# The third sum's bias from VectorE, ten gathered tiles in it, and 39 tiles of counts

## The diff under test

`GATHERED` goes from (22, 18, 9) to (22, 18, 10). The third sum then has 39 dense tiles, in nine blocks of four and one of three, and ten gathered ones, 200 gathers. The first sum builds 39 tiles of counts in place of 40, at the same number of steps. The bias of the third sum was a matmul of one row (`m.b3`) with one row (`root`) in each block and each gathered tile; it is now one VectorE operation on each block and each turned tile, `root * b3 + sum`, written into `agg` in place of the root row that it read. ScalarE's scaled Relu, which read PSUM before, follows it in place on `agg`. VectorE takes the marks of the gathered rows and the biases in one order, by the list of steps. The bias as a column is made once, ahead of the sum, by a transpose. The load of `root_row` into a buffer of the third sum is gone.

```diff
@@ -37,7 +37,7 @@
 ROW_STEP = 4
 GROUP_CHUNKS = 4
 ROW_GROUPS = 4
-GATHERED = (22, 18, 9)
+GATHERED = (22, 18, 10)
 LEAD = 16
 LEAD_WEIGHT = 2
 TURN_LAG = 2
@@ -81,7 +81,7 @@
     GROUP = 2 * CHUNK_RING
     groups = m.chunks // GROUP
     Q, T, B = BLOCK_TILES, max(m.tiles, BLOCK_TILES * GROUP_TILES), BLOCK_TILES * GROUP_TILES
-    assert B == m.tiles - min(GATHERED)
+    assert B >= m.tiles - min(GATHERED)
     n_main = m.full_tiles * P
     with Stage(nc) as ctx:
         pads_zero = ctx.sem("pads_zero")
@@ -682,8 +682,8 @@
     groups_of = P // GROUP_NODES
     R = STRAY_RING
     loops = m.chunks // R
-    width = D if root_row is None else P
-    own = m.h if root_row is None else m.t3_halves
+    width = D if not biased else P
+    own = m.h if not biased else m.t3_halves
     terms = [(k, half) for k in range(width // P) for half in range(2)]
     lead = LEAD if build else 0
     steps = lead + blocks * m.tiles
@@ -716,8 +716,9 @@
         landed = [sem(f"landed{j}") for j in range(R)]
         group_free, tile_free, moved, index_ready, stray_hot, summed = (
             sem("group_free"), sem("tile_free"), sem("moved"), sem("index_ready"), sem("stray_hot"), sem("summed"))
-        if root_row is not None:
-            root, root_landed = buf("root", [1, m.tiles * P]), sem("root_landed")
+        if biased:
+            root = m.agg_flat[:, 0:m.tiles * P]
+            b3_col, b3_turned, b3_kept, rectified = buf("b3_col", [P, 1]), sem("b3_turned"), sem("b3_kept"), sem("rectified")
         block = ctx.enter_context(nc.Block())
 
         def branch(eng, in_groups, anywhere):
@@ -777,9 +778,6 @@
 
         @block.sync
         def _(sp):
-            if root_row is not None:
-                sp.dma_start(root[:], root_row.rearrange("(o n) -> o n", o=1)).then_inc(root_landed, 16)
-
             def in_groups():
                 for b in range(blocks):
                     if build:
@@ -818,15 +816,17 @@
                         act.dma_start(counts[t, :, :], staging[:, t % STAGING, :, :].rearrange("p h n -> p (h n)"))\
                             .then_inc(stored[t % STAGING], 16)
 
-                def keep_sum(out, in_):
-                    if root_row is None:
-                        return nc.scalar.copy(out, in_)
-                    return nc.scalar.activation(out, in_, ACT.Relu, scale=m.t3_scale[:, 1:2])
+                def rectify(first, n):
+                    at = m.agg[:, 0, first * P:(first + n) * P]
+                    nc.scalar.activation(at, at, ACT.Relu, scale=m.t3_scale[:, 1:2]).then_inc(rectified, 1)
 
                 def keep_block(b):
+                    if biased:
+                        act.wait_ge(block_kept, b + 1)
+                        return rectify(b * Q, tiles_of(b))
                     act.wait_ge(block_done, b + 1)
                     for k in range(width // P):
-                        keep_sum(m.agg[:, k, b * Q * P:(b * Q + tiles_of(b)) * P], block_ps(b, k))\
+                        nc.scalar.copy(m.agg[:, k, b * Q * P:(b * Q + tiles_of(b)) * P], block_ps(b, k))\
                             .then_inc(block_kept, 1)
 
                 def keep_row(i):
@@ -836,9 +836,12 @@
                     nc.scalar.copy(row_sum[:, i % 2, :], row_ps(i)).then_inc(row_kept, 1)
 
                 def keep_turned(i):
+                    t = row_tile(i)
+                    if biased:
+                        act.wait_ge(turned_kept, i + 1)
+                        return rectify(t, 1)
                     act.wait_ge(turned, i + 1)
-                    t = row_tile(i)
-                    keep_sum(m.agg[:, 0:width // P, t * P:(t + 1) * P], turned_ps()).then_inc(turned_kept, 1)
+                    nc.scalar.copy(m.agg[:, 0:width // P, t * P:(t + 1) * P], turned_ps()).then_inc(turned_kept, 1)
 
                 for s in range(steps + TURN_LAG):
                     for n in pairs_at(s) if s < steps else ():
@@ -849,6 +852,8 @@
                         keep_row(i)
                     if lead < s + 1 <= steps and (s + 1 - lead) % m.tiles == 0:
                         keep_block((s + 1 - lead) // m.tiles - 1)
+                if biased:
+                    act.wait_ge(rectified, blocks + gathered)
 
             def anywhere():
                 with act.Fori(0, m.tiles) as w:
@@ -925,8 +930,31 @@
                             if c % half_tile == half_tile - 1 and c // half_tile + 2 < 2 * gathered:
                                 mark_rows(c // half_tile + 2)
                 else:
-                    for n in range(2 * gathered):
-                        mark_rows(n)
+                    def add_bias(out, first, n, in_):
+                        return nc.vector.scalar_tensor_tensor(out, root[:, first * P:(first + n) * P], b3_col[:, 0:1], in_,
+                                                              ALU.mult, ALU.add)
+
+                    def bias_block(b):
+                        dve.wait_ge(block_done, b + 1)
+                        add_bias(m.agg[:, 0, b * Q * P:(b * Q + tiles_of(b)) * P], b * Q, tiles_of(b),
+                                 block_ps(b, 0)).then_inc(block_kept, 1)
+
+                    def bias_turned(i):
+                        dve.wait_ge(turned, i + 1)
+                        t = row_tile(i)
+                        add_bias(m.agg[:, 0, t * P:(t + 1) * P], t, 1, m.ps[:, 7, 0:P]).then_inc(turned_kept, 1)
+
+                    mark_rows(0)
+                    mark_rows(1)
+                    marks_after = {ceil_div((n - 1) * half_tile, G) * G - 1: n for n in range(2, 2 * gathered)}
+                    for s in range(steps + TURN_LAG):
+                        for i in rows_turning(s):
+                            bias_turned(i)
+                        for c in chunks_at(s) if s < steps else ():
+                            if c in marks_after:
+                                mark_rows(marks_after[c])
+                        if s < steps and (s + 1) % m.tiles == 0:
+                            bias_block((s + 1) // m.tiles - 1)
 
             def anywhere():
                 nc.vector.tensor_copy(places[:], m.iota[:]).then_inc(moved, 1)
@@ -948,6 +976,10 @@
 
                     nc.vector.tensor_scalar(places[:], places[:], float(P), None, ALU.add).then_inc(moved, 1)
 
+            if biased:
+                dve.wait_ge(b3_turned, 1)
+                nc.vector.tensor_copy(b3_col[:], m.ps[:, 7, 0:1]).then_inc(b3_kept, 1)
+                dve.wait_ge(b3_kept, 1)
             branch(dve, in_groups, anywhere)
 
         @block.tensor
@@ -977,9 +1009,6 @@
                         mm.then_inc(used, 1)
 
                 def add_own(b):
-                    if root_row is not None:
-                        nc.tensor.matmul(block_ps(b, 0), m.b3[0:1, :], root[0:1, b * Q * P:(b * Q + tiles_of(b)) * P],
-                                         start=False, stop=False, skip_group_check=True)
                     for q in range(tiles_of(b)):
                         for k, half in terms:
                             mm = nc.tensor.matmul(block_ps(b, k)[:, q * P:(q + 1) * P],
@@ -998,10 +1027,6 @@
                         for half in range(2):
                             nc.tensor.matmul(row_ps(i), m.ident_h[:], own[:, row_tile(i), half * width:(half + 1) * width],
                                              start=(half == 0), stop=False, skip_group_check=True)
-                        if root_row is not None:
-                            t = row_tile(i)
-                            nc.tensor.matmul(row_ps(i), root[0:1, t * P:(t + 1) * P], m.b3[0:1, :], start=False,
-                                             stop=False, skip_group_check=True)
                     if c % G == 0:
                         pe.wait_ge(row_landed[n % row_groups], 16 * G * (n // row_groups + 1))
                     for half in range(2):
@@ -1065,8 +1090,9 @@
                     group(w, loops - 1, True)
                     nc.tensor.drain().then_inc(summed, 1)
 
-            if root_row is not None:
-                pe.wait_ge(root_landed, 16)
+            if biased:
+                nc.tensor.transpose(m.ps[:, 7, 0:P], m.b3[:], m.ident[:]).then_inc(b3_turned, 1)
+                pe.wait_ge(b3_kept, 1)
             branch(pe, in_groups, anywhere)
 
 
...
@@ -2944,7 +2970,7 @@
-2944,7 +2970,7 @@
-            sum_edges(nc, m, "e3", table3, counts, GATHERED[2], root_row=root_row)
+            sum_edges(nc, m, "e3", table3, counts, GATHERED[2], biased=True)

```

More of the change, by code:

```diff
@@ L671, in _, with sum_edges @@
                 last.then_inc(turned, 1)
-def sum_edges(nc, m, tag, table, counts, gathered, build=False, root_row=None):
+def sum_edges(nc, m, tag, table, counts, gathered, build=False, biased=False):
     Q, L, S, C, G = BLOCK_TILES, HI_PER_LOAD, COUNT_RING, CHUNKS, GROUP_CHUNKS
@@ L942, in anywhere @@
                     dve.wait_ge(summed, w + 1)
-                    if root_row is None:
+                    if not biased:
```

## What the kernel has to compute

```python
def _gcn_layer(h_in, W, b, src, dst, norm, deg_inv, n):
    h = h_in @ W
    msg = h[src] * norm[:, None]
    agg = jax.ops.segment_sum(msg, dst, num_segments=n)
    return agg + h * deg_inv[:, None] + b
...
h = jax.nn.relu(_gcn_layer(x, W1, b1, src, dst, norm, deg_inv, n))
h = jax.nn.relu(_gcn_layer(h, W2, b2, src, dst, norm, deg_inv, n))
h = jax.nn.relu(_gcn_layer(h, W3, b3, src, dst, norm, deg_inv, n))
return h @ Wp + bp
```

## Where the time went without the edit

| what | us |
|---|---|
| time, median of 3 runs (2714.63 to 2718.73) | 2714.74 |
| the profiled execution's own time | 2719.97 |
| its span in the trace | 2718.3 |
| PE / DVE / ACT / POOL busy over the span | 2277.3 / 1575.0 / 1045.5 / 1437.3 |
| first sum, 320 to 700 us: PE / DVE / ACT / POOL busy in these 380 us | 375.0 / 352.0 / 224.4 / 286.9 |
| third sum, 1420 to 1600 us: PE / DVE / ACT / POOL busy in these 180 us | 179.8 / 19.3 / 9.3 / 122.1 |
| third sum: first count matmul / last own matmuls start | 1368.20 / 1625.09 |
| third sum, 1420 to 1600 us: DMA busy share, moved | 0.91 to 0.92, 296 to 304 GB/s |

### Its profile

One profiled execution on the slowest core, in us unless ns is written; L12 is line 12 of the kernel. 1 busy time (PEld: TensorE's weight loads), 2 busy tenths in 40 slices (PEclk: granted clock), 3 DMA queues, 4 the chain that ended last, 5 costly groups with the idle time before them and its releaser, 6 DMA issues. The chain is left out here.

```text
span 2718.3 us, 41490 instructions
## 1 busy us (share of the span) xinstructions
PE 2277.3 (84%) x14122; PEld 1641.4 (60%) x14122; DVE 1575.0 (58%) x2963; ACT 1045.5 (38%) x2553; POOL 1437.3 (53%) x1573
## 2 busy tenths in 40 slices
PE   6726999999985999999889996799986540899996
PEld 5714666666662555555545554699964530799996
DVE  7797999999984111111111108566686871577776
ACT  5144555555540011010100003455566540666663
POOL 1066777777704767777376644011102737266666
PEclk9997999999997999999999998899988555899998
DMA  7046888888835666666389973100013321332210
GB/s 241 9 147 230 304 314 310 308 297 303 283 123 204 215 200 207 214 200 206 116 281 301 297 252 98 36 0 0 0 35 90 108 60 55 96 97 67 87 34 3
DMA packets 241309, 436.87 MB, mean 161 GB/s; under 512 B 40982, under 2 KB 202024, under 8 KB 235895
## 3 DMA queue, kind: packets, MB, share of 16 engines
q1 hardware_dynamic: 179448, 241.32, 27.6%
q0 software_dynamic: 54688, 128.21, 15.1%
q10 hardware_dynamic: 7008, 65.21, 6.2%
HBM read 330.07 MB, written 116.37 MB: 164 GB/s over the span
## 5 line engine op out<-in xcount | busy, mean ns | idle before, releaser
L869 POOL DMA_INDIRECT e_row_ring<-table,row_source x620 | 594.1, 958 | 266.9 <-issue 225.8
L1424 POOL DMA_INDIRECT e_row_ring<-table,row_source x360 | 344.9, 958 | 230.3 <-issue 190.4
L973 PE MATMUL ps<-e_counts,x 128*128 128x512 f16 (+1 forms) x1372 | 400.9, 374 | 12.1 <-DMA e_counts<-counts 11.5
L1546 PE MATMUL ps<-e_counts,x 128*128 128x512 f16 (+1 forms) x1568 | 390.8, 374 | 18.6 <-DMA e_counts<-counts 16.8
L813 ACT CAST e_staging<-ps 128x392 f16<-128x392 f32 x640 | 307.9, 487 | 249.1 <-PE ps L964 227.1
L907 DVE TENSOR_TENSOR e_hot_hi<-digits,ps 128x1568 f16<-128x1568 f16 x160 | 284.8, 1780 | 0.0
L964 PEld LDWEIGHTS ps<-e_hot_hi,e_hot_lo 128*128 128x128 f16 x1280 | 178.6, 146 | 139.2 <-ACT e_staging L813 27.0
L973 PE MATMUL ps<-e_counts,agg 128*128 128x512 f16 x980 | 234.8, 381 | 16.2 <-DMA e_counts<-counts 16.2
L964 PE MATMUL ps<-e_hot_hi,e_hot_lo 128*128 128x196 f16 x1280 | 219.4, 258 | 19.8 <-DVE e_hot_hi L907 14.2
L1546 PEld LDWEIGHTS ps<-e_counts,x 128*128 128x128 f16 x1568 | 152.9, 98 | 134.3 <-DMA e_counts<-counts 17.2
L904 DVE TENSOR_TENSOR e_hot_lo<-digits,ps 128x1024 f16<-128x1024 f16 x160 | 194.8, 1217 | 53.1 <-PE ps L964 52.0
(11 more groups left out here) (423 smaller groups left out, 5036.7 us busy)
## 6 DMA issues: line engine op xcount, KB each, us to landing
e_counts<-counts SPq DMA_DIRECT2D x161, 896.0 KB
counts<-e_staging ACTq DMA_DIRECT2D x40, 1568.0 KB
exp_w<-in_ffn_w SPq DMA_DIRECT2D x16, 1024.0 KB
e_row_ring<-table,row_source POOLq DMA_INDIRECT x980
table<-x SPq DMA_DIRECT2D x98, 128.0 KB, 1.9
e_counts<-counts SPq DMA_DIRECT2D x14, 672.0 KB
x<-slots SPq DMA_DIRECT2D x64, 130.0 KB, 5.2
heads_table<-proj_out SPq DMA_DIRECT2D x49, 130.0 KB, 3.0
```

The source lines that it names most:

```text
L869: nc.gpsimd.indirect_dma_start(out=row_ring[:, x % (row_groups * G), :], out_offset=None, in_=table[:, :], in_offset=bass.IndirectOffsetOn ...
L973: mm = nc.tensor.matmul(block_ps(b, k), own[:, h, half_of(k, half)], ring[:, n % S, 0:tiles_of(b), h % L, :], start=(h == 0 and half == 0) ...
L1424: nc.gpsimd.indirect_dma_start(out=row_ring[:, x % (row_groups * G), :], out_offset=None, in_=table[:, :], in_offset=bass.IndirectOffsetOn ...
L1546: mm = nc.tensor.matmul(block_ps(b, k), m.h[:, h, half_of(k, half)], ring[:, n % S, 0:tiles_of(b), h % L, :], start=(h == 0 and half == 0) ...
```

## On the chip

About level: a run takes 0.34% less time than it did.

Over eight runs each, the kernel before took 2716.3 us (2714.5 to 2721.8) and the changed one 2707.6 us (2704.7 to 2709.5). The ratio is 0.9966, with a 95% interval of 0.9955 to 0.9976: faster by 0.34%, or 9 us. The profiled execution of after took 2707.4 us, its span in the trace is 2705.6 us.

The account below looks back on a forecast made before the run. The prediction took GpSimd's issue of gathers to bound the third sum once TensorE was freed. Its terms, 9 - 0.7 + 4 = 12 us off 2714.7, gave 2703 us, with 2695 to 2709 in 8 of 10 cases.

Parts of the forecast that it names:

- TensorE is freed of about 16 us in the third sum: Third sum: no bias matmuls (11.2 + 4.4 us), narrower last block (5.9 us), less up to 5.5 us for the tenth tile.
- GpSimd needs 200 x 1.26 = 252 us and becomes the bound: Third sum: last gather issued near 1613, landing 3 us later; the sum ends near 1617, not 1626, 9 us gained.
- The bias and the Relu in series give back 0.7 us: End of the third sum: bias and rectification run one after the other behind the last block, costing about 0.7 us.
- The first sum gives 4 us: First sum: one tile fewer saves TensorE 5.4 us of build matmuls; the pace of gathers limits the gain to 4 us.
- The rival, a fall of the granted clock by the waits, 2722 us: Third sum: late gathers keep TensorE waiting until its granted clock falls, ending near 2722 us; slower was given 0.03.

## Looking back

### Why the prediction was right

The main cause of the outcome: with the bias matmuls gone, the third sum ends when GpSimd has started its last gather, not when TensorE is done with its own work. The change frees TensorE of about 14 us there and asks GpSimd for 20 more gathers. GpSimd can start one every 1.26 us, and from the first gather to TensorE's last own matmul the kernel before took 264.6 us for 180 of them: 225.5 us of starts, 6.2 us behind the last start as in the changed kernel, and so 33 us to spare. The 20 gathers take 25 us of these, and 8 us of TensorE's 14 are gained. When 19 of the 200 gathers were left out and TensorE's work was kept, another 9 us appeared: the time from TensorE's first count matmul to its last own one fell from 252.5 to 243.6 us, and the kernel from 0.9966 to 0.9932 of the time before.

Point by point:

- **TensorE is freed of about 16 us in the third sum.** Nearly right. TensorE's time from the first count matmul to the last own one is 243.6 us without the gathers' limit (the run with 19 gathers left out) against 257.5 before, so 14 us, though 2.7 us of waiting for the first rows are still in it. The matmuls of the narrower last block take 18.5/98 = 0.19 us each against 0.24, so 5 us of the 5.9 that were counted.
- **GpSimd needs 200 x 1.26 = 252 us and becomes the bound; the last rows land, by an estimate, 3 us after their gather is started, and the sum ends near 256 us after its first gather.** Right as to the bound. The gathers took 250.6 us from first to last and TensorE ended 256.8 us after the first, where it took 264.6 us before: 7.8 us gained of the 9 that were forecast. TensorE took up the last rows 2.9 us after their gather had started, but ended only 6.2 us after that start, where about 4 were allowed. One more gathered tile cost 25.7 us of gathers and made the kernel 0.54% slower than the one before, though it moves about as many bytes (by the sizes, 1.6 MB of counts less and 1.3 MB of rows more).
- **The bias and the Relu in series give back 0.7 us.** Right for the two operations: ScalarE ends 1.6 us behind TensorE's last own matmul where it ended 1.0 us behind it before, with VectorE's operations (0.87 us) and ScalarE's (0.91 us) partly over each other. But from ScalarE's end to the next stage's first matmul it is 2.0 us in place of 0.9, a cost of 1.1 us that the prediction has no term for. That gap was 0.9 us in both kernels with the bias as a matmul, and 1.1, 1.1, 1.5 and 2.0 us in the four with the bias on VectorE; what makes it wasn't tried.
- **The start of the third sum.** The prediction has no term for it. The first gather starts 4.7 us after the start of the second sum's last write, where it was 5.8 us. The load of the root row, which is gone, isn't the reason: with ten gathered tiles and the bias still a matmul, and so with that load, it was 4.7 us too, and with nine tiles and without the load 5.7 us. TensorE's first count matmul comes 8.65 us sooner on the clock of the two traces, 4.0 us of it at this start, but as the gathers set the end, only the 1.1 us count.
- **The first sum gives 4 us, as it builds one tile of counts less.** The sum's own work ended 4.7 us sooner, but 1.7 us of that were lost in a longer gap before the update behind it, so 3.0 us are left. The gap is 6.8 us in all three kernels whose third sum gathers ten tiles and 5.0 to 5.1 us in the three that gather nine or eleven, wherever the bias is; why wasn't tried. The build matmuls got 5.8 us shorter, and 4.1 us more went to waits for gathered rows, as the prediction argued from the pace of GpSimd. (It put the 405 gathers at 510 of about 545 us; by their busy and idle time they span 388.3 + 135.1 = 523 us.) That pace isn't the whole story in this stage: with 38 tiles the sum's work ended another 2.9 us sooner, at the same number of gathers. How GpSimd, VectorE and TensorE share the limit there stays open.
- **The rival, a fall of the granted clock by the waits, 2722 us.** Inside the sum it didn't come: the granted clock is 1.00 (2.4 GHz) from 1410 to 1590 us with the change, and 0.98 even with eleven gathered tiles, where TensorE is idle for 10% of the time. At the start of the sum the clock is low in both kernels, 0.50 (1.2 GHz) behind the idle time between the stages. It rises 2.6 us after the first count matmul before, but 11.3 us after it with the change, where a wait of 2.6 us for the first rows lies between. So TensorE's earlier start went into slow matmuls. As the gathers set the end, that cost nothing here.

Together, 9 - 0.7 + 4 = 12 us were forecast. The traces show 7.2 + 3.0 = 10.2 us in the stages reached, and the medians 8.7 us, with an interval of 6.5 to 12 us. The gaps between the stages, of which the prediction has none, account for 1.1 - 1.1 - 1.7 = -1.7 us. The rest of the difference lies within the spread of the runs. The measured time, 2707.6 us, is 4.9 us above 2714.7 - 12 = 2702.7: 3.3 us of that are gain that didn't come, and 1.6 us come from the time before, 2714.7 by three runs and 2716.3 by eight. It lies in the upper part of the range given, 1.4 us below its end.

The two halves of the change differ in worth. The bias on VectorE alone, with nine gathered tiles, took 0.9953 (0.9937 to 0.9970) of the time before; the tenth gathered tile alone, with the bias still a matmul, 0.9981 (0.9971 to 0.9990); both, 0.9966. They don't add, since each spends the same slack: the tile fits beside TensorE's work only as long as TensorE has the bias matmuls to do. By these ratios the bias alone is the better kernel by 3.5 us, though the two intervals overlap. The traces point the same way: the spans are 2701.5 and 2705.6 us, and TensorE takes 243.8 against 252.5 us in the third sum, of which the first sum gives back 2.3.

The Trainium skill, "DMA: Bandwidth & Descriptors", section "Anatomy of one DMA — SWDGE (gpsimd) path", puts most of a DMA's fixed 2 us down to the receipt of the write, and calls the generation of descriptors small. Of this case's trace only the last gather fits: it started at 1605.89 us, and TensorE took its group up at 1608.81, so it landed within 2.9 us. At the ten places where TensorE waited for rows, it could go on only 4.3 to 6.1 us after the start of the group's last gather (at 1601.24, for one, after a start at 1595.82), with the counts' loads running beside it. Nor is the start of a gather a small cost here: 0.96 us busy and 0.30 us of pause for each gather of 128 rows, 1.26 us back to back, and a chain of 200 is timed by that, not by the landing, as the ring of 16 never made GpSimd wait longer than its pause of 0.30 us.

### What to carry to other kernels

When two engines run side by side and nearly level, write down for each what it needs alone; work taken from one is worth only the distance to the other, and giving the other more to do in the same change eats it. The slack of the engine that runs ahead is more than its waits: here GpSimd was seen to wait for TensorE for 22.3 us, but it also ended 17.4 us ahead of TensorE where 6.2 us suffice, and in all it had 33 us to spare. Twenty gathers of 1.26 us fit into 33 us, but would not have fitted into 22. After freeing an engine, look again at how the work is split: with the bias on VectorE nine gathered tiles did at least as well as ten, and eleven much worse.

### What the runs showed of the hardware

With a small load ahead of the large one on the same queue, the third sum's first count matmul came later. In the two kernels that load the root row (25 KB) on SyncE's queue ahead of the first counts, TensorE's first count matmul starts 7.1 and 7.4 us after the first gather; in the four without it, 4.3 us. The timeline of the kernel before at this place:

```profile
1359.77 0.29 SPq L781 DMA_DIRECT2D e_root<-root_row  x1
...
1361.00 12.93 SPq L793 DMA_DIRECT2D e_counts<-counts  x4
...
1368.20 2.74 PE L973 MATMUL ps<-e_counts,agg 128*128 128x512 f16 x6 [14.74 <-DMA e_counts<-counts]
```

From the start of the counts' first issue to the matmul it is 7.2 us here and 4.95 us after. In these two kernels TensorE also waits for the row itself before it starts, though the profile names the counts as what came last. Whether that wait, the queue or the row's destination on a single partition makes the difference wasn't tried.

A DMA busy share of 0.92 to 0.97 was not yet a limit. It was 0.92 at 300 GB/s before, 0.95 at 308 GB/s with the change, and 0.97 at 320 GB/s with nine gathered tiles, and in none of these did TensorE wait more than 1.5 us in all for counts behind the first load. With eleven gathered tiles it was 0.87 at 282 GB/s: the share and the bytes go up and down together, at 324 to 330 GB/s for a share of 1.
